# Values products of two key chunks a step, a forward scan in three parts, and last blocks with more work on ScalarE

## The edit

The values step takes chunks 2j and 2j+1 together: it waits for the probabilities of both, then adds both. The ring of probabilities has seven buffers. The token weights and bias now lie in the last of them until it is needed, and the identity matrix is loaded by itself. The backward scan runs first, whole; the forward one runs in three parts, one per part of tokens. In the last blocks, block 5 is normalised on ScalarE, the subtraction of the rounding constant moves from DVE into ScalarE's copy behind the transposition, which now is one of f32, and the store of the last 13 rows of a block is issued by ScalarE. Three of seven normalisations and one of the five shifts of maxima done by PE change their engine or way. All priorities and some assumed durations are new.

```diff
-RING = 6
+RING = 7
-BY_VECTOR = {(0, 0), (0, 2), (1, 0), (1, 1), (2, 0), (3, 0), (4, 1)}
-SHIFTED_BY_PE = {(0, 0), (0, 1), (1, 0), (1, 1), (1, 2)}
+BY_VECTOR = {(0, 0), (0, 2), (1, 0), (1, 2), (2, 0), (4, 0)}
+SHIFTED_BY_PE = {(0, 0), (0, 1), (1, 1), (1, 2)}
...
-    "scores": score_work, "values": lambda layer, p, g, k: [("PE", 0.69 if queries_of(p, k) == TP else 0.44)],
+    "scores": score_work, "values": lambda layer, p, g, j: [("PE", sum(queries_of(p, 2 * j + i) for i in range(2)) * 0.00175 + 0.22)],
...
-LINE = 3.1
-HOP = 0.05
+LINE = 3.5
+HOP = 0.15
...
-FIRST = {("ao", 0): 391, ("ao", 0, 0): 8, ("ao", 0, 1): -51, ("ao", 0, 2): 58, ("ao", 1): 277, ("ao", 1, 0): -97,
...
+FIRST = {("ao", 0): 326, ("ao", 0, 0): 6, ("ao", 0, 1): -24, ("ao", 0, 2): 103, ("ao", 1): 397,
...
-                for k, kb in enumerate(KEYS[p]):
-                    for s in score_steps(layer, p, g, k):
+                for j in range(len(KEYS[p]) // 2):
+                    both = [s for k in (2 * j, 2 * j + 1) for s in score_steps(layer, p, g, k)]
+                    for s in both:
                         add(s, shift_of(layer, p, g), *[("pack", w, NG - 1) for w in range(2)] * ((layer, p) == (0, 0)))
-                    add(("values", layer, p, g, k), *score_steps(layer, p, g, k), ("v", layer, kb),
...
+                    add(("values", layer, p, g, j), *both, *[("v", layer, KEYS[p][k]) for k in (2 * j, 2 * j + 1)],
...
+    add(("scan2",), ("scan",))
     add(("prepare",))
     for p in range(NP):
-        add(("tok", p), ("scan",))
+        add(("tok", p), ("scan2",) if p else ("scan",))
...
-        w_first = sb("w_first", [128, D + 128])
-        w_tok, identf = w_first[:, 0:D], w_first[:, D:D + 128]
-        b_tok = sb("b_tok", [128, D])
+        ident = sb("ident", [128, 128])
+        identf = ident[:]
...
-        probs = sb("probs", [TB, RING, GH * TP])
+        probs_t = sb("probs", [128, RING, GH * TP])
+        probs = probs_t[0:TB]
+        w_tok, b_tok = probs_t[:, RING - 1, 0:D], probs_t[:, RING - 1, D:2 * D]
...
             def storelast(s, t):
                 sp.wait_ge(s_tail[t], TAIL_STORED)
-                for rows in (slice(0, 112), slice(112, TB)):
-                    sp.dma_start(out[t * TB + rows.start:t * TB + rows.stop, :], res[rows, t, :]).then_inc(s_stored, 16)
+                sp.dma_start(out[t * TB:t * TB + 112, :], res[0:112, t, :]).then_inc(s_stored, 16)
...
-            def values(s, layer, p, g, k):
+            def values(s, layer, p, g, pair):
+
+                for k in (2 * pair, 2 * pair + 1):
+                    await_probs(layer, p, g, k)
+                for k in (2 * pair, 2 * pair + 1):
+                    sum_values(layer, p, g, k)
...
             def qtlast(s, t):
-                take(pe, s)
-                pe.wait_ge(s_tail[t], TAIL_QUANT)
+                o = take(pe, s)
+                pe.wait_ge(s_tail[t], TAIL_ROUNDED)
                 for c in range(KC):
-                    last = nc.tensor.transpose(low_view(s)[:, c * 128:c * 128 + TB], q_last(t)[:, c * 128:(c + 1) * 128],
-                                               identb[0:TB, 0:TB])
+                    last = nc.tensor.transpose(o[:, c * 128:c * 128 + TB], xh[:, t, c * 128:(c + 1) * 128], identf[0:TB, 0:TB])
...
             def qtlast(s, t):
-                await_full(act, s)
-                rows = low_view(s)[:, 0:KC * 128].rearrange("p (c n) -> p c n", c=KC)
-                consumed(copy(qt_last(t), rows[:, :, 0:TB]), s)
+                o = await_full(act, s)
+                rows = o[:, 0:KC * 128].rearrange("p (c n) -> p c n", c=KC)
+                consumed(nc.scalar.activation(qt_last(t), rows[:, :, 0:TB], ACT.Identity, bias=nmagic[:, 0:1], scale=1.0), s)
+
+            def applylast(s, t):
+                if t == LAST[0]:
+                    return
+                act.wait_ge(s_root[t], 3)
+                nc.scalar.activation(xn[:, t, :], res[:, t, :], ACT.Identity, bias=offset[:, t:t + 1],
+                                     scale=rstd[:, t:t + 1]).then_inc(s_tail[t], 1)
+
+            def storelast(s, t):
+                act.wait_ge(s_tail[t], TAIL_STORED)
+                act.dma_start(out[t * TB + 112:(t + 1) * TB, :], res[112:TB, t, :]).then_inc(s_stored, 16)
...
-                v.tensor_tensor_scan(fwd[:, 1:T], factor, xin[:, 1:T], fwd[:, 0:1], ALU.mult, ALU.add).then_inc(s_scan, 1)
                 v.tensor_tensor_scan(bwd[:, 0:T - 1][:, ::-1], factor, xin[:, 0:T - 1][:, ::-1],
                                      bwd[:, T - 1:T], ALU.mult, ALU.add).then_inc(s_scan, 1)
+                scan_part(0)
+
+            def scan_part(p):
+
+                at = max(p * TP, 1)
+                n = (p + 1) * TP - at
+                v.tensor_tensor_scan(fwd[:, at:at + n], decay[:].broadcast_to([128, n]), xin[:, at:at + n], fwd[:, at - 1:at],
+                                     ALU.mult, ALU.add).then_inc(s_scan, 1)
+
+            def scan2(s):
+                for p in range(1, NP):
+                    dve.wait_ge(s_scan, p + 1)
+                    scan_part(p)
...
                 step(v.tensor_scalar(xh[:, t, :], xh[:, t, :], -INT8_MAX, MAGIC, ALU.max, ALU.add), t)
-                dve.wait_ge(s_tail[t], TAIL_ROUNDED)
-                step(v.tensor_scalar(q_last(t), xh[:, t, :], MAGIC, None, ALU.subtract), t)
```

More of the change, by code:

```diff
@@ L146 @@
 WORK = {
-    "scan": [("DVE", 4.0)], "prepare": [("POOL", 0.7)], "picks": [("POOL", 0.9)], "b2": [("DVE", 2.8)],
+    "scan": [("DVE", 2.2)], "scan2": [("DVE", 1.2)], "prepare": [("POOL", 0.7)], "picks": [("POOL", 0.9)], "b2": [("DVE", 2.8)],
     "bias1": [("PE", 1.0), ("DVE", 0.1), ("POOL", 1.6)],
@@ L168 @@
     "turnlast": [("PE", 0.3), ("DVE", 0.5)], "aolast": [("PE", 0.15), ("ACT", 0.3)], "wolast": [("PE", 0.35), ("DVE", 0.35)],
-    "statslast": [("DVE", 0.55), ("POOL", 0.8)], "applylast": [("DVE", 0.35)], "quantlast": [("DVE", 1.9)],
-    "qtlast": [("PE", 0.15), ("ACT", 0.3)], "ffnlast": [("PE", 0.3), ("DVE", 0.4)], "storelast": [("DVE", 0.35), ("SP", 0.7)],
+    "statslast": [("DVE", 0.55), ("POOL", 0.8)], "applylast": lambda t: [("DVE", 0.45)] if t == LAST[0] else [("ACT", 0.5)], "quantlast": [("DVE", 1.55)],
+    "qtlast": [("PE", 0.45), ("ACT", 0.3)], "ffnlast": [("PE", 0.3), ("DVE", 0.4)], "storelast": [("DVE", 0.45), ("SP", 0.4), ("ACT", 0.4)],
     "qt": [("PE", 0.25), ("ACT", 0.5)], "ffn": [("PE", 0.45), ("DVE", 0.8)], "store": [("DVE", 0.7), ("SP", 0.47)],
@@ L181 @@
 CROWDED = 4.0
-MOVE = {"out": lambda layer, w, p, piece: 1.1 + 0.35 * len(PIECES[p][piece]), "store": lambda p: 2.0, "storelast": lambda t: 1.0,
+MOVE = {"out": lambda layer, w, p, piece: 0.75 + 0.45 * len(PIECES[p][piece]), "store": lambda p: 2.0, "storelast": lambda t: 1.0,
         "loads": lambda: 6.5, "loads2": lambda: 4.5,
         "strips": lambda layer, w, p, piece: 0.62 * len(strips_of(w, p, piece))}
-FIRST = {("ao", 0): 391, ("ao", 0, 0): 8, ("ao", 0, 1): -51, ("ao", 0, 2): 58, ("ao", 1): 277, ("ao", 1, 0): -97,
[L187 to L228, removed]
[5 rows of a table removed]
[L234 to L245, removed]
@@ L247 @@
-FROM = {"scan": 4.7, "prepare": 10.0, "picks": 110.0, "b2": 90.0, "bias1": 60.0, "rhs": 170.0, "w2": 30.0}
+FIRST = {("ao", 0): 326, ("ao", 0, 0): 6, ("ao", 0, 1): -24, ("ao", 0, 2): 103, ("ao", 1): 397,
+         ("ao", 1, 0): -130, ("ao", 1, 1): -126, ("aolast", 4): -199, ("aolast", 5): 1, ("apply", 0): 29,
+         ("apply", 0, 0): -83, ("apply", 0, 1): 24, ("apply", 0, 2): 2, ("apply", 1, 0): -31,
+         ("apply", 1, 1): -38, ("apply", 1, 2): 7, ("apply", 2, 0): 42, ("apply", 2, 1): -80,
+         ("apply", 2, 2): 92, ("apply", 3, 0): -39, ("apply", 3, 1): -40, ("apply", 3, 2): 189,
+         ("apply", 4, 0): -13, ("apply", 4, 1): -89, ("applylast", 4): -191, ("applylast", 5): -15,
+         ("copies", 0): -108, ("copies", 1): 201, ("copies1", 0): -2, ("copies1", 1): 77, ("ffn", 0): 287,
+         ("ffn", 1): 122, ("ffnlast", 4): -88, ("ffnlast", 5): 57, ("high1", 1): 62, ("logit", 0): 125,
+         ("logit", 1): -40, ("logit", 2): 47, ("low", 0, 0): -118, ("low", 0, 1): 99, ("low", 1, 0): -28,
+         ("low", 1, 1): 102, ("low0", 0): 134, ("low0", 1): -209, ("low1", 0): 14, ("low1", 1): -131,
+         ("mask", 0): 249, ("mask", 1): 36, ("mask", 2): -87, ("max", 0): 46, ("max", 0, 0): 56,
+         ("max", 0, 1): -132, ("max", 0, 3): -14, ("max", 0, 4): -46, ("max", 0, 5): 85, ("max", 0, 6): -47,
+         ("max", 0, 7): 53, ("max", 1): -204, ("max", 1, 0): 40, ("max", 1, 1): 141, ("max", 1, 2): 128,
+         ("max", 1, 3): -84, ("max", 1, 4): -90, ("max", 1, 5): -46, ("max", 1, 6): -89, ("max", 1, 7): 86,
+         ("mid", 0, 0): 128, ("mid", 0, 1): -149, ("mid", 1, 0): 56, ("mid", 1, 1): -172, ("mid0", 0): -122,
+         ("mid0", 1): -67, ("mid1", 0): 70, ("mid1", 1): -170, ("out", 0): 608, ("out", 0, 0): -85,
+         ("out", 0, 1): -3, ("out", 1, 0): 124, ("out", 1, 1): -29, ("pack", 0): -266, ("pack", 0, 0): 136,
```

(98 more changed lines are left out.)

17 lines of the change are left out of this document (8 added, 9 removed), and 13 rows, old and new, of the table FIRST.

## The computation

```python
h = ewma_both_ways(x).T @ W.T + b                      # (fwd + bwd) / 2 of two scans, alpha 0.1
h = h + softmax(causal(q k' / 16)) v @ Wo              # q, v, k from layernorm(h) @ Wqvk
h = h + mask_of_top1 * (gelu((LN * s_e + b_e) @ W1_e + b1_e) @ W2_e + b2_e)   # 8 experts, top 1
h = h + softmax(causal(rot(q) rot(k)' / 4)) v @ Wo'    # q, k, v from layernorm(h) @ Wqkv'
h = h + int8_product(layernorm(h), rhs)                # rows and columns scaled by absmax / 127
```

## The kernel as it stood

| | before |
|---|---|
| time, median of 3 runs | 304.77 us (304.16 to 313.1) |
| the profiled execution: time, span of its slowest core | 302.74 us, 301.0 us |
| PE busy, of the span | 266.6 us, 89% |
| PE weight loads (beside PE) | 184.1 us, 61% |
| DVE busy | 226.3 us, 75% |
| ACT busy | 191.0 us, 63% |
| POOL busy | 68.4 us, 23% |
| values products (L980), 768 instructions | 53.1 us |
| score products (L962), 384 | 60.2 us |
| products for the maxima (L931), 384 | 68.5 us |

### One profiled run, no edit

One profiled execution on the slowest core, in us unless ns is written; L12 is line 12 of the kernel. 1 busy time (PEld: TensorE's weight loads), 2 busy tenths in 40 slices (PEclk: granted clock), 3 DMA queues, 4 the chain that ended last, 5 costly groups with the idle time before them and its releaser, 6 DMA issues. The chain is left out here.

```text
span 301.0 us, 6560 instructions; the slowest of 8 cores (297.0 to 301.0 us)
## 1 busy us (share of the span) xinstructions
PE 266.6 (89%) x2420; PEld 184.1 (61%) x2420; DVE 226.3 (75%) x685; ACT 191.0 (63%) x329; POOL 68.4 (23%) x127
## 2 busy tenths in 40 slices
PE   0968999999999999999978999799899999999932
PEld 0737986576656675666746598765666765675410
DVE  4658778987879999600688599759994998995684
ACT  8677567577757645868065383583877778884611
POOL 9360003314111122500155100222021212120220
PEclk9999999999999999999998799989999999999975
DMA  7300696793000000000000004700253000000011
GB/s 103 105 0 0 141 216 124 146 299 118 2 3 1 2 2 2 4 0 2 0 0 1 0 2 113 177 21 0 83 151 80 0 2 3 0 18 20 1 34 37
DMA packets 10737, 15.15 MB, mean 50 GB/s; under 512 B 1378, under 2 KB 8528, under 8 KB 10704
## 3 DMA queue, kind: packets, MB, share of 16 engines
q1 hardware_dynamic: 10596, 14.69, 19.7%
q10 hardware_dynamic: 108, 0.02, 0.0%
HBM read 10.84 MB, written 3.84 MB: 49 GB/s over the span
## 5 line engine op out<-in xcount | busy, mean ns | idle before, releaser
L1240 ACT ACTIVATE probs<-st 125x500 f32<-125x500 f32 x168 | 91.2, 586 | 36.5 <-PE st L962 33.3
L1539 DVE CUSTOM_DVE_ANT_0 bank<-bank,causal 125x500 f32<-125x500 f32 (+1 forms) x128 | 76.6, 628 | 8.7 <-PE bank L931 8.1
L931 PE MATMUL bank<-kp,qp 96*125 96x250 bf16 (+1 forms) x384 | 68.5, 268 | 1.2 <-ACT qp L1187 0.3
L962 PE MATMUL st<-qp,kp 99*125 99x250 bf16 (+1 forms) x384 | 60.2, 265 | 3.0 <-ACT probs L1240 2.3
L1405 POOL TENSOR_SCALAR_AFFINE_SELECT probs<-probs 125x500 f32<-125x500 f32 x48 | 30.8, 645 | 132.2 <-ACT probs L1240 132.2
L931 PEld LDWEIGHTS bank<-kp,qp 96*125 96x125 bf16 x384 | 42.7, 136 | 24.7 <-issue 11.2
L980 PE MATMUL acc<-probs,va 125*17 125x250 f32 (+1 forms) x768 | 53.1, 355 | 0.1
L962 PEld LDWEIGHTS st<-qp,kp 99*125 99x125 bf16 x384 | 39.2, 137 | 14.5 <-ACT probs L1240 11.4
L1542 DVE TENSOR_REDUCE mx<-bank 125x1 f32<-125x250 f32 (+2 forms) x88 | 41.6, 483 | 7.6 <-PE bank L935 3.8
L1187 ACT ACTIVATE qp<-bank 3x1000 bf16<-3x1000 bf16 (+1 forms) x28 | 27.4, 994 | 9.0 <-PE bank L1167 6.8
L1187 ACT ACTIVATE xt<-bank 128x500 f32<-128x500 f32 (+4 forms) x24 | 12.8, 533 | 24.3 <-PE bank L849 14.4
(11 more groups left out here) (184 smaller groups left out, 394.6 us busy)
## 6 DMA issues: line engine op xcount, KB each, us to landing
spread<-parts SPq DMA_DIRECT2D x8, 375.0 KB, 4.6
qp<-spread SPq DMA_DIRECT2D x24, 125.0 KB, 3.1
kp<-spread SPq DMA_DIRECT2D x24, 125.0 KB, 3.9
w<-in_w SPq DMA_DIRECT2D x2, 512.0 KB, 7.8
w_qvk<-in_wqvk SPq DMA_DIRECT2D x1, 768.0 KB, 9.2
w_qkv<-in_wqkv SPq DMA_DIRECT2D x1, 768.0 KB, 10.6
w_o<-in_wo SPq DMA_DIRECT2D x2, 256.0 KB, 8.2
misc<-in_misc SPq DMA_DIRECT2D x1, 506.0 KB, 5.7
```

The source lines that it names most:

```text
L931: last = mm(o[0:TB, j * n + k:j * n + k + w], qp[0:KROWS, p, h0 + j, i % BP * TB:(i % BP + 1) * TB], kp[layer][0:KROWS, (k0 + k) // TP, h0 ...
L962: last = mm(st[n % SBANKS][0:TB, j * nq:(j + 1) * nq], kp[layer][:, kb // BP, h, kb % BP * TB:(kb % BP + 1) * TB], qp[:, p, h, TP - nq:TP] ...
L1240: nc.scalar.activation(probs[:, chunk % RING, half * 500:(half + 1) * 500], st[n % SBANKS][0:TB, 0:500], ACT.Exp, scale=scale).then_inc(s_ ...
L1539: ins = v.tensor_tensor_reduce(o[0:TB, 0:n], o[0:TB, 0:n], causal[:, SPLIT * TB - n:SPLIT * TB], 1.0, NEG, ALU.add, ALU.max, to)
```

## A guess before measuring

PE was taken to bound the kernel where most of the change acts, the second attention. 5.5 (pairs) + 1.2 (start) + 1.0 (end) = 7.7 us off 304.8, about 297; 296.8 us predicted, 8 in 10 between 291 and 302.

## Timing with the edit

The kernel now needs 1.0% more time.

The changed kernel takes 307.7 us (median; 306.3 to 308.9 in four runs) where the kernel before takes 304.7 us: a ratio of 1.010, with a 95% interval of 1.006 to 1.015. It is slower by one per cent, within the band of 2% and outside what the measurement leaves open. The forecast was 296.8 us. Of the eight cores, the median span went from 298.5 to 303.9 us.

What follows compares the result with a forecast made beforehand.

Steps and rivals of the forecast that it cites:

- The start: First token product, said to wait for two scans, now for the backward scan and a third of the forward: 1.2 us less.
- The pairs' work: Values products in the attention: 96 chunks become 48 pairs, saving 6.2 us, up to 12.5; 5.5 us reach the end.
- the way out: PE's change from values products to the next product: one merge saves 0.13 us, 48 merges 6.2 us.
- the way in: PE's change from bf16 products to values products: probably costs as much again, an estimate without a row; up to 12.5 us together.
- the new order to be neutral within 3 us: Whole kernel: new priorities reorder everything else and can add or take some 3 us.
- Both stretches that the prediction read: Two 30 us stretches in the second attention: PE busy 28.79 and 29.57 us, at full clock.
- The end: Last blocks: DVE loses two subtractions and one normalisation, stores go out from two queues: 1.0 us less.
- The stated way to the slower side: PE waits 0.2 us on most pairs for the second exponential, reordered steps wait for banks: 305 us; within 2% had 0.33.

## Looking back

### Why the prediction was wrong

The prediction forecast 296.8 us, faster; the kernel came out at 307.7, slower by 1% (ratio 1.010, 1.006 to 1.015). Main cause: PE's work between the first and the last values product fell by about 7 us, but its idle time there grew by 6.2 us, and the clock of TensorE fell to half at two of the new waits, which cost another 6.7 us. With idle products, whose results are overwritten, put into those two waits, and nothing coming earlier, the ratio is 0.994 (0.987 to 1.002) instead of 1.010. So with the clock kept up the kernel is back at the time of before, and the 6 us from there to the forecast went mainly into added waits.

- **The start (forecast 1.2 us less): nothing.** The first token product was said to wait for two scans, and now for one and a third. On the slowest core of before the second scan ends at 8.48 us, but the first instructions of PE, which take the first scan alone, start behind that scan, from 6.96 us on; the fourth starts at 8.37 and the fifth, the first on the second scan, at 8.79, 0.42 us later like the ones ahead of it: it was ready without a wait.

```profile
6.73 1.76 DVE L1445 TENSOR_TENSOR_SCAN hidden<-decay,hidden,parts 128x749 f32<-128x749 f32 x1
...
6.96 7.12 PE L869 MATMUL bank<-w_first,hidden 128*125 128x256 f32 x24 [6.96 <-DVE hidden L1444]
```

  From 10.5 us on the same instructions start 0.22 us apart, so that the first ones probably run at the lower clock, 1.2 of 2.4 GHz; the trace has no record of the clock before 10.4 us. PE at that pace was the limit, not the scan: 3.7 us from the first product to the first addition before, 3.8 after.
- **The pairs' work (forecast 6.2 to 12.5 us, 5.5 to reach the end): the way out held, the way in did not show in the sum, and all of it was lost again.** Two chunks together hold PE for 0.96 us, apart for 1.10. Before, PE changed to values products some 87 times, since a few chunks stood together already, and now 48 times. With the clock kept up the values products hold PE for 41.0 us instead of 46.5 (from each product's start to the next one's, without gaps): 5.5 us. The way in costs 0.09 us, not 0.13: in the kernel before two score products hold PE for 0.31 us ahead of a values product and 0.22 between products for the maxima. But score products and those for the maxima together hold it for 87.4 us now and 87.1 before. PE's whole work there is 213.4 us (232.8 less 16.6 idle and 2.8 of the idle products) against 220.5; of these 7.1 us less, 2.1 come from the shift of maxima that left PE, not from the pairs. The Trainium skill ("TensorEngine Tiling (Array Packing)", Key Properties) says that changing the tiling mode drains the engine; the trace agrees, as score products hold PE 0.31 us ahead of these four-column-strip products and 0.22 to 0.27 ahead of others.
- **The step that failed: a saving on the busiest engine was taken to reach the end, and the new order to be neutral within 3 us.** Of the 5.5 us nothing reached the end: the stretch between the first and the last values product took 239.5 us instead of 233.2. The single chunks were not only work. They stood between score products and filled the time in which a score bank waits for its exponential. Joined in the order and code of before, with nothing else changed, they left those waits open: 6.9 us instead of 2.2, 20.3 us of idle time in all instead of 12.7, and the kernel took 1.019 of the time. The new order does better with the same pairs where its clock is kept up (0.994 with idle products in two waits, against 1.016 for the new code walked in the order of before, which has one shift more on PE), and setting its chunks apart again costs it 9% (1.084). But it has PE waiting 8.0 us for exponentials and 6.3 us for the row maxima's parts, where before it was 2.3 and 0.4.
- **Where two of the new waits come from.** Both waits of 1.7 us end with a chain of four small DVE operations that split the row maxima, of 0.17 us each as a rule. In one chain the first took 1.81 us, in the other the first three took 0.55, 0.55 and 0.64, each while GpSimd was copying or masking. Together that is some 2.9 us more than at 0.17 each, and the two waits are 3.4 us. In the kernel before, on the same core 5, none of the 64 such operations took over 0.5 us. The new order put the two engines' work side by side there; that GpSimd is what slows DVE was not tried by itself.
- **The clock was read as constant.** Both stretches that the prediction read showed 1.00, and idle time was priced at its own length. From two waits of 1.7 and 1.4 us for DVE on, most cores run at half clock for 10.2 and 6.8 us, which is up to 5.1 and 3.4 us of time: a wait can cost more than twice itself on top. The Trainium skill ("TensorE: Matmul & The Clock Gate", A second HAM failure mode: psum-queue depth-cycling) tells of a kernel in which short idle times between groups of products made the clock go back and forth; the trace agrees, with a granted clock of 0.52 over ten microseconds, and 1.00 there once PE had idle products to run.
- **The end (forecast 1.0 us less): 2.5 us on core 5**, from 16.9 to 14.4 behind the last values product. The new steps alone give about 1.1 (16.2 to 16.5 us with pairs only, 15.2 to 15.3 with all of the new code in the order of before); the rest comes with the new order, in which PE has no product of the part before left to do there. That part was not forecast.

The sum over core 5: 0.6 later at the start; between the first and last values products 6.3 more (about 7.1 less work, 6.2 more idle time and, as what is left, about 7 by the clock); 2.5 less at the end; 4.4 in all, 297.4 to 301.8.

The stated way to the slower side had two halves. PE waiting 0.2 us on most pairs for the second chunk is not what happened: values products waited for exponentials 5 times, 2.8 us in all, and with each chunk awaited by itself the kernel got no faster (ratio 1.015, 1.000 to 1.031). That reordered steps wait for banks did happen: score products wait 14 times, 5.2 us in all, for the exponentials that free theirs. The time of 305 us that was said for it is nearer than the forecast, but the clock was not in it. It is still open why the clock falls at two of the four waits for row maxima and, on most cores, not behind the other two, of 1.1 and 1.7 us. Which part of the new priorities or engine choices brought the other waits was not tried alone; moving two of the waiting steps later in PE's order only moved the waits (ratio 1.022), since the products put ahead of them waited for a DMA and for ScalarE.

### What to carry to other kernels

Before two small pieces of work on the busiest engine are joined to save its changes of mode, look at what stands around each of them: a piece that fills the wait of its neighbour is worth its whole length there, not only the saved change. Price a new wait of TensorE by the clock behind it as well as by its length, and test that with idle products in the wait, which separate the two in one run. A saving read from an engine that is 97% busy reaches the end only in an order that keeps it so. And where a wait ends with a chain of very short operations, look at what the other engines do at that moment.
